# Attention after a fused layer: the next batch's x is split a batch ahead, its keys are projected within the last chunk's products and its values within its first scores

## What was changed

- Before batch 0 its projection stays as it was, but the split parts of x are also stored to DRAM (`hi_spill`, `lo_spill`), and the queries are loaded from there already split.
- During each chunk of batch b, one chunk of batch b+1 is loaded from `s_spill`, normalised (ScalarE), split (VectorE) and stored to the two spills. The preparation of queries on VectorE (`prep`) is gone, in the last batch too.
- The keys of batch b+1 (14 units of 6 matmuls) are projected between the products of the last chunk of batch b. They overwrite the keys of batch b, whose last scores are done by then.
- The values of batch b+1 (25 tiles of 6 matmuls, 256 columns each) are projected in PSUM's two output banks: 20 between the scores of chunk 0 of batch b+1, and 5 behind them. Their input is loaded in groups of four tiles, to the memory of `p_f`, `p_hi` and `p_lo`.

Cut to its core:

```diff
 AT_SPREAD, AT_SCALE, AT_ADD, AT_RESIDUAL = 4, 8, 12, 20
+AT_NORM, AT_SPLIT = 6, 9
+AT_NORM_LAST, AT_SPLIT_LAST = 3, 5
+
+
+T_ORDER = [2, 3, 4, 5, 6, 0, 1]
+LOADS = len(T_ORDER) + NCH - 2
+SKIPPED = len(T_ORDER) - 2
+T_UNITS = 2 * NCH
+VGROUP = 4
+VGROUPS = (NMT + VGROUP - 1) // VGROUP
+V_LATE = 20
+V_STEP = [4 + 4 * i // 5 for i in range(V_LATE)]
+AT_SPREAD_ONLY, AT_SCALE_ONLY = 2, 5
...
     x_v = x.rearrange("b (k p) h w -> b p k (h w)", p=PART)
+    hi_spill = nc.dram_tensor("hi_spill", (PART, HALVES, TOTAL), F32, kind="Internal").ap()
+    lo_spill = nc.dram_tensor("lo_spill", (PART, HALVES, TOTAL), F32, kind="Internal").ap()
...
     scores = place("scores", [PART, NMT, CHUNK])
+    xv_at = cursor[0]
     p_f = place("p_f", [PART, FRING, CHUNK])
     p_hi = place("p_hi", [PART, PRING, CHUNK], F32R)
     p_lo = place("p_lo", [PART, PRING, CHUNK], F32R)
+    vwide = VGROUP * PART
+    assert xv_at + 4 * HALVES * vwide * 4 <= cursor[0]
+    xv_hi, xv_lo = ([place(f"xv_{t}{i}", [PART, HALVES, vwide], F32R,
+                           at=xv_at + (2 * i + q) * HALVES * vwide * 4) for i in range(2)]
+                    for q, t in enumerate(("hi", "lo")))
     xq_hi = place("xq_hi", [PART, 2, HALVES, CHUNK], F32R)
     xq_lo = place("xq_lo", [PART, 2, HALVES, CHUNK], F32R)
-    xq_f = place("xq_f", [PART, 2, HALVES, CHUNK])
+    xn_at = cursor[0]
+    xn = place("xn", [PART, HALVES, CHUNK])
+    xn_lo = place("xn_lo", [PART, HALVES, CHUNK], F32R, at=xn_at)
+    xn_hi = place("xn_hi", [PART, HALVES, CHUNK], F32R)
...
+    def v_group(q):
+
+        first, last = q * VGROUP, min((q + 1) * VGROUP, NMT)
+        return MOFF[first], sum(MT[first:last])
+
+    def t_dst(t, u):
+
+        return t[:, u % 2, T_ORDER[u // 2] * CHUNK:(T_ORDER[u // 2] + 1) * CHUNK]
...
+            def load_query(b, at):
+
+                sp.wait_ge(xq_loaded, 2 * 16 * (LOADS * b + at))
+                n = b * NCH + (T_ORDER[at] if at < len(T_ORDER) else at - SKIPPED)
+                for t, spill in ((xq_hi, hi_spill), (xq_lo, lo_spill)):
+                    sp.dma_start(t[:, at % 2].bitcast(F32),
+                                 spill[:, :, n * CHUNK:(n + 1) * CHUNK]).then_inc(xq_loaded, 16)
+
+            def load_keys(b, at):
+                if at >= 2:
+                    sp.wait_ge(t_done, T_UNITS * (b - 1) + 2 * (at - 1))
+                load_query(b, at)
+
+            def load_values(b, q):
+
+                if q < 2:
+                    sp.wait_ge(pv_done, ONE + b * NCH * NMT)
+                    sp.wait_ge(sum_added, ONE + b * NCH * (NMT - 1))
+                else:
+                    sp.wait_ge(v_done, NMT * (b - 1) + (q - 1) * VGROUP)
+                at, w = v_group(q)
+                for t, spill in ((xv_hi, hi_spill), (xv_lo, lo_spill)):
+                    sp.dma_start(t[q % 2][:, :, 0:w].bitcast(F32),
+                                 spill[:, :, b * PIX + at:b * PIX + at + w])\
+                      .then_inc(xv_loaded[q % 2], 16)
+
+            def prepare(b, j):
+
+                n = b * NCH + j
+                if n > NCH:
+                    sp.wait_ge(xn_spilled, 2 * 16 * (n - NCH))
+                sp.dma_start(xn[:, :, :], s_spill[:, :, n * CHUNK:(n + 1) * CHUNK])\
+                  .then_inc(xn_loaded, 16)
+                sp.wait_ge(xn_split, n - NCH + 1)
+                for t, spill in ((xn_hi, hi_spill), (xn_lo, lo_spill)):
+                    sp.dma_start(spill[:, :, n * CHUNK:(n + 1) * CHUNK], t[:, :, :].bitcast(F32))\
+                      .then_inc(xn_spilled, 16)
...
+            def spill_piece(q):
+
+                sp.wait_ge(xp_split, q + 1)
+                w = PIECES[q]
+                for t, spill in ((xp_hi, hi_spill), (xp_lo, lo_spill)):
+                    sp.dma_start(spill[:, :, q * PIECE:q * PIECE + w],
+                                 t[q % 2][:, :, 0:w].bitcast(F32)).then_inc(xp_spilled[q % 2], 16)
+
+            for q, w in enumerate(PIECES):
+                if q >= 2:
+                    spill_piece(q - 2)
+                sp.dma_start(xp_f[q % 2][:, :, 0:w],
+                             s_spill[:, :, q * PIECE:q * PIECE + w]).then_inc(xp_loaded[q % 2], 16)
+            load_residual(0)
+            sp.wait_ge(xp_spilled[0], 2 * 16)
+            for at in range(SKIPPED, SKIPPED + 2):
+                load_query(0, at)
+            for q in range(len(PIECES) - 2, len(PIECES)):
+                spill_piece(q)
+            for i in range(2):
+                sp.wait_ge(xp_spilled[i], 2 * 2 * 16)
+
+            for b in range(BATCH):
+                following = b + 1 < BATCH
+                for j in range(NCH):
+                    if j + 2 < NCH:
+                        sp.wait_ge(qk_done, (b * NCH + j + 1) * NMT)
+                        load_query(b, SKIPPED + j + 2)
+                    elif following:
+                        sp.wait_ge(qk_done, (b * NCH + j + 1) * NMT)
+                        load_keys(b + 1, j + 2 - NCH)
+                    if following:
+                        prepare(b + 1, j)
+                    if following and j == NCH - 1:
+                        load_keys(b + 1, 2)
+                        load_keys(b + 1, 3)
+                    if j:
+                        store_out(b, j - 1)
+                        load_residual(b * NCH + j)
+                if following:
+                    sp.wait_ge(xn_spilled, 2 * 16 * (b + 1) * NCH)
+                    for at in range(4, len(T_ORDER)):
+                        load_keys(b + 1, at)
+                    for q in range(VGROUPS):
+                        load_values(b + 1, q)
+                        if q == 1:
+                            store_out(b, NCH - 1)
+                            load_residual((b + 1) * NCH)
...
+            def normalise(t, done):
+                for k in range(HALVES):
+                    A(t[:, k], t[:, k], ACT.Identity, bias=c1("bias4", 2)[:, k:k + 1],
+                      scale=c1("scale4", 2)[:, k:k + 1]).then_inc(done, 1)
+
+            def t_high(b, u):
+                act.wait_ge(t_done, T_UNITS * b + u + 1)
+                A(t_dst(t_hi, u), ps[:, u % SRING, 0:CHUNK], ACT.Copy).then_inc(t_hi_done, 1)
+
+            def v_high(b, i):
+                m = MT[i]
+                act.wait_ge(v_done, NMT * b + i + 1)
+                A(v_hi[0:m, i], ps[0:m, BANK_O + i % 2, 0:CIN], ACT.Copy).then_inc(v_hi_done, 1)
...
+                        act.wait_ge(xr_loaded, g * 16 + 16)
+                        normalise(x_res, xr_normed)
+                    if following and i == (AT_NORM if ahead else AT_NORM_LAST):
+                        act.wait_ge(xn_loaded, g * 16 + 16)
+                        normalise(xn, xn_normed)
+                    if following and not ahead and i % 2 == 0:
+                        t_high(b, i // 2)
+                if following and not ahead:
+                    t_high(b, T_UNITS - 1)
+                evac_out(g)
+
+            def scores_of(n, before):
                 for i in range(NMT):
-                    evac(b * NCH, i, b * NCH * NMT)
+                    evac(n, i, n * NMT)
+                    if before is not None:
+                        for v in range(V_LATE):
+                            if V_STEP[v] == i:
+                                v_high(before, v)
+                if before is not None:
+                    for v in range(V_LATE, NMT):
+                        v_high(before, v)
+
+            def batch(b, following):
                 with act.Fori(0, NCH - 1) as j:
-                    stage(b * NCH + j, True)
-                stage(b * NCH + NCH - 1, False)
+                    stage(b, j, True, following)
+                stage(b, NCH - 1, False, following)
+
+            for i in range(2):
+                act.wait_ge(xp_spilled[i], 2 * 2 * 16)
+            scores_of(0, None)
+            with act.Fori(0, BATCH - 1) as b:
+                batch(b, True)
+                scores_of((b + 1) * NCH, b)
+            batch(BATCH - 1, False)
...
-            def prep(g, slot):
-
...
+            def split(n):
+
+                dve.wait_ge(xn_normed, (n + 1) * HALVES)
+                copy(xn_hi[:, :, :], xn[:, :, :]).then_inc(xn_hi_done, 1)
+                dve.wait_ge(xn_hi_done, n + 1)
+                dve.tensor_tensor(xn_lo[:, :, :], xn[:, :, :], xn_hi[:, :, :].bitcast(F32),
+                                  ALU.subtract).then_inc(xn_split, 1)
+
+            def t_low(b, u):
+                dve.wait_ge(t_hi_done, T_UNITS * b + u + 1)
+                dve.tensor_tensor(t_dst(t_lo, u), ps[:, u % SRING, 0:CHUNK],
+                                  t_dst(t_hi, u).bitcast(F32), ALU.subtract).then_inc(t_lo_done, 1)
+
+            def v_low(b, i):
+                m = MT[i]
+                dve.wait_ge(v_hi_done, NMT * b + i + 1)
+                dve.tensor_tensor(v_lo[0:m, i], ps[0:m, BANK_O + i % 2, 0:CIN],
+                                  v_hi[0:m, i].bitcast(F32), ALU.subtract).then_inc(v_lo_done, 1)
...
```

(286 more changed lines are left out.)

235 lines of the change are left out of this document (38 added, 197 removed).

## What the kernel has to compute

```python
def _L1_conv_ref(x, Wq, Wk, Wv, gamma):
    B, C, H, W = x.shape
    N = H * W                      # 3136 pixels, C = 256
    xt = x.reshape(B, C, N)
    q = jnp.einsum('oc,bcn->bon', Wq, xt)
    k = jnp.einsum('oc,bcn->bon', Wk, xt)
    v = jnp.einsum('oc,bcn->bon', Wv, xt)
    energy = jnp.einsum('bon,bom->bnm', q, k)
    attn = jax.nn.softmax(energy, axis=-1)
    out = jnp.einsum('bcm,bnm->bcn', v, attn).reshape(B, C, H, W)
    return gamma * out + x
```

## Baseline

| what | value |
|---|---|
| time, median of 3 runs | 3152.05 us (3151.24 to 3152.94) |
| the profiled execution's own time | 3150.3 us, span 3147.9 us |
| TensorE matmul busy | 2820.2 us, 90% |
| VectorE busy | 2375.7 us, 75% |
| ScalarE, GpSimd busy | 1629.1 us, 1496.2 us |
| granted TensorE clock, whole span | 0.926 |
| one chunk with scores beside the products (1716.0 to 1779.8 us) | 63.8 us, TensorE busy 63.8, VectorE 49.8, clock 1.00 |
| a batch's projection (2092.0 to 2141.3 us) | 49.3 us, TensorE busy 38.3, VectorE 30.9, clock 0.90 |
| preparing a later chunk's queries on VectorE, within one chunk | scale 1.8, round 0.6, subtract 1.1 us |
| DMA | 114.03 MB, mean 36 GB/s |

### One profiled run, no edit

How to read it: one execution, slowest core, us unless ns; L and a number is a source line. 1 busy time by engine, 2 the same in 40 slices (tenths; PEclk the granted TensorE clock), 3 DMA queues, 4 the chain that set the end, 5 groups by cost and what they waited for, 6 DMA issues and landing times.

```text
span 3147.9 us, 48891 instructions
## 1 busy us (share of the span) xinstructions
PE 2820.2 (90%) x12817; PEld 2366.8 (75%) x12817; DVE 2375.7 (75%) x3527; ACT 1629.1 (52%) x2858; POOL 1496.2 (48%) x1010
## 2 busy tenths in 40 slices
PE   7996388888888699999789999979999988999997
PEld 3885255555555588899688999868998977899995
DVE  4318499999999567778757787775777786677777
ACT  4214333434342356666546666654666655566665
POOL 3000699999995024445504454431454451244455
PEclk8998588888886799999899999989999999999999
DMA  6000222222221200001110000020010002000010
GB/s 182 0 0 0 73 60 63 73 70 69 74 61 38 76 1 18 17 17 35 36 42 1 18 30 23 17 77 1 1 35 17 17 24 71 1 18 17 17 35 18
DMA packets 78318, 114.03 MB, mean 36 GB/s; under 512 B 18466, under 2 KB 75106, under 8 KB 78178
## 3 DMA queue, kind: packets, MB, share of 16 engines
q1 hardware_dynamic: 78210, 112.72, 12.0%
HBM read 66.61 MB, written 25.69 MB: 29 GB/s over the span
## 4 chain that ended last, share of the span: by engine, by line
PE 70%; issue 13%; DVE 11%; POOL 2%; ACT 1%; DVEq 1%; SPq 1%; DMA 1%; POOLq 0%; ACTq 0%
PE ps L1092 69%; DVE buf L937 5%; DVE p_lo L1017 2%; POOL buf L601 1%; DVE stats L923 1%; POOL p_sum L622 1%; ACT xp_f L721 1%; DVEq L930 0%; SPq L413 0%; PE ps L1283 0%; ACT p_hi L756 0%; DVE xp_hi L783 0%; ACT y_raw L678 0%; DVE p_f L1064 0%; DVE y_lo L879 0%
## 5 line engine op out<-in xcount | busy, mean ns | idle before, releaser
L622 POOL TENSOR_TENSOR p_sum<-p_f,p_sum 128x448 f32<-128x448 f32 (+1 forms) x644 | 768.9, 1194 | 663.7 <-DVE p_lo L1017 659.3
L1092 PE MATMUL ps<-staged,path_w 98*128 98x448 f32 x1792 | 571.8, 463 | 138.4 <-DVE buf L937 92.8
L937 DVE SCALAR_TENSOR_TENSOR buf<-ps,buf 128x896 f32<-128x896 f32 x616 | 620.1, 1077 | 44.4 <-PE ps L1092 35.8
L1092 PEld LDWEIGHTS ps<-staged,path_w 98*128 98x128 f32 x1792 | 381.2, 234 | 328.7 <-DVE buf L937 250.6
L1010 DVE TENSOR_TENSOR row_max<-ps,row_max 128x448 f32<-128x448 f32 (+1 forms) x644 | 399.0, 620 | 251.0 <-ACT scores L744 251.0
L756 ACT ACTIVATE p_hi<-p_f 128x448 fp32r<-128x448 f32 (+1 forms) x700 | 404.1, 577 | 335.3 <-PE ps L1092 329.4
L1092 PE MATMUL ps<-p_hi,v_hi 128*128 128x448 f32 (+1 forms) x1400 | 533.3, 381 | 46.8 <-DVE p_lo L1017 46.4
L601 POOL TENSOR_TENSOR buf<-buf,buf 128x896 f32<-128x896 f32 x252 | 531.3, 2108 | 50.7 <-ACT buf L706 33.8
L1017 DVE TENSOR_TENSOR p_lo<-p_f,p_hi 128x448 fp32r<-128x448 f32 (+1 forms) x700 | 539.5, 772 | 3.5 <-ACT p_hi L756 1.3
L1092 PE MATMUL ps<-xq_hi,t_hi 128*128 (+1 forms) x1400 | 529.9, 378 | 5.2 <-DVE v_lo L983 5.2
L1092 PE MATMUL ps<-p_lo,v_hi 128*128 128x448 f32 (+1 forms) x1400 | 518.1, 370 | 0.0
(11 more groups left out here) (145 smaller groups left out, 3035.3 us busy)
## 6 DMA issues: line engine op xcount, KB each, us to landing
xq_f<-s_spill SPq DMA_DIRECT2D x30, 448.0 KB, 4.5
x_ring<-in_x SPq DMA_DIRECT2D x28, 448.0 KB, 4.3
staged<-y_hi SPq DMA_DIRECT2D x224, 56.0 KB, 1.9
x_again<-in_x SPq DMA_DIRECT2D x28, 448.0 KB, 3.5
s_spill<-buf SPq DMA_DIRECT2D x28, 448.0 KB, 3.2
x_res<-s_spill SPq DMA_DIRECT2D x28, 448.0 KB, 4.2
out<-o_buf SPq DMA_DIRECT2D x28, 448.0 KB, 2.7
xp_f<-s_spill SPq DMA_DIRECT2D x12, 896.0 KB, 5.1
```

The source lines that it names most:

```text
L622: pool.tensor_tensor(p_sum[0:m, :], p_f[0:m, i % FRING], (p_f[0:m, 0] if i == 1 else p_sum[0:m, :]), ALU.add)\
L937: dve.scalar_tensor_tensor(acc, ps[:, s:s + 2, 0:CHUNK], 0.0, acc, ALU.max, ALU.add).then_inc(dve_read, 1)
L1092: return nc.tensor.matmul(out, lhsT, rhs, start=start, stop=stop)
```

## Expected

TensorE was taken to bound the steady chunks, so the gain lay in seams: 140.2 to 62.3 + 51.8 + 3 = 117.1 us, 69 over three. With 5 us for start and end, 3152 - 69 - 5 = 3078 us, range 3062 to 3098.

## Timing with the edit

Change in run time: -0.15%.

The changed kernel takes 3147.68 us (median of 20 runs, 3144.66 to 3152.74), the kernel before 3153.38 us in the same comparison. The ratio is 0.9985, with a 95% interval of 0.9979 to 0.9992: faster by 0.15%, about 4.7 us (0.0015 x 3153), where 74 us had been forecast.

What follows compares the result with a forecast made beforehand.

Steps and rivals of the forecast that it cites:

- VectorE sets the last chunk still: Last chunk of a batch: VectorE stays its bound, 55.2 - 3.5 + 1.9 + 8.7 = 62.3 us, with TensorE's 47.9 us beneath.
- other side: Last chunk and seams: key units, low parts and late loads lock each other; seams exceed 140.2 by 3 us, about 3160; slower 0.02.
- The next stretch is TensorE's: Scores behind the last chunk: TensorE sets them, scores 30.7 plus 150 value matmuls 21.1, so 51.8 us.
- 3 us for hand-overs and small stalls: In each seam: 3 us allowed for hand-overs and small stalls of the value loads.
- The steady chunks: Chunks with scores and products together: TensorE-bound at full clock, 63.8 us, and the change adds nothing to TensorE there.
- 2 us forecast for the start: First projection: no query load wait (about 4 us), but piece loads queue behind the spills; 2 us gained.
- 3 for the end: Final chunk: it loses its unused query preparation, 3 us gained.

## Review

### Why the forecast missed: the work was moved well, but two orders of instructions and a jump gave the time back

**The main cause.** A seam is the time from the start of a batch's last chunk to the first product of the next batch. The change took the projection, a stretch of about 50 us, out of each seam and spread its matmuls over the last chunk and the first scores. The seam from batch 1 to 2 still took 144.7 us, against 140.2 before, because TensorE, with its stream in fixed order, stood before operands that came late. Three faults did this, and with the three mended together the kernel took 3059.2 us instead of 3147.7. The largest is the order of SyncE's queue: it issued the loads of the split x for the key projections behind waits that have nothing to do with them. With those loads alone issued earlier the kernel took 3103.5 us; measured against the kernel before, that is 41 us more gain than the change alone gave.

**What the forecast had for a seam, and what it was.** 117.1 us were forecast and 144.7 measured. A key unit is one of the 14 pieces of the key projection, a value tile one of the 25 of the value projection.

| part | forecast | measured | what made the difference |
|---|---|---|---|
| last chunk with key units | 62.3 | 74.0 | x for key chunks loaded late |
| scores with all value tiles | 51.8 | 65.0 | low parts of values behind the maxima |
| hand-over | 3 | 5.75 | jump to the top of the batch loop |

With the three faults mended the seam took 113.6 us and the kernel 3059.2, which is below even the forecast of 3078. So the time that the forecast missed is in these faults.

**"VectorE sets the last chunk still": wrong.** The forecast took VectorE's work as the length of the last chunk and counted the loads of split x as hidden. In the changed kernel VectorE idles there for 24 us, and TensorE stands twice before a key unit, for 4.3 and 8.9 us. TensorE takes its stream in order, so the products of the chunk stand behind that key unit. The first late load was issued at 2051.2 us, because SyncE first waited for the split of the next batch's last chunk and issued its stores, though the two key units that had used the load's slot were done about 11 us before and its data had long been stored. The second, at 2076.6 us, stood behind the store of an output chunk, which waits for a GpSimd sum. Either load takes 5.2 to 5.4 us to land. Behind each wait TensorE also ran at half its clock (granted 0.50, which is 1.2 GHz) for some 3.3 and 5.3 us. The step that failed is this: loads of 5 us were taken as hidden without following the queue that issues them. The forecast had named late loads, but only as its unlikely other side.

Issued early, the loads brought the chunk to 60.8 us, close to the 62.3 forecast, but not for the forecast's reason. TensorE was then busy for 55.5 us of it and VectorE for 50.4. The forecast had given TensorE 47.9 us, since it counted 234 of the 261 matmuls in the stretch, and at full clock where 0.97 was granted. On VectorE's side it gave `p_lo` its old 1212 ns; in the changed chunk it took 942 ns, which over 23 instructions balances most of the key low parts (8.7 us, as forecast). So that the sum came out near is in part luck.

**"The next stretch is TensorE's", with 51.8 us: wrong by 13.2 us.** The forecast priced the scores of chunk 0 and all value matmuls as TensorE's work without a stop. TensorE was busy for 52.2 of the 65.0 us, near the forecast, and idle for the rest: 10.5 us of it waiting for `v_lo`, 1.4 us for the last maximum. That the busy time came out near is partly luck too. The price of 0.14 us for a value matmul was an average over 66 value matmuls and 18 wider key matmuls; value matmuls alone follow each other at 0.12 us, and the time saved by that went to six other matmuls in the stretch and to the tail of each run of matmuls, which the forecast left out. As to the wait: only two PSUM banks serve the values, so the value product after next needs the low part of this one. VectorE took that low part behind the running maximum of the next score tile, which waits for that tile's product and its eviction, and TensorE stood for up to 1.7 us at a time. With the low part taken ahead of the maximum the kernel gained 22 us more than by the change alone (3122.1 us). The forecast summed the engines' times and never followed the ring of two banks around.

**3 us for hand-overs and small stalls: short.** Two of three seams end in a stop in which no semaphore is awaited, 5.75 us here behind the last awaited low part (6.6 us of idle time for TensorE). The third seam, whose batch is written out behind the loop, has none, and with the batch loop written out on TensorE, ScalarE and VectorE all seams are without it: 3128.4 us, 16 us more gain than by the change alone, or 8 for each jump. In the kernel before, the jump stood at the head of the projection, where TensorE idled for 6.6 us anyway until x was loaded, normalised and split. That the change laid the jump bare by emptying that stretch is argued from this and was not tested by itself. During the stop the only DMA traffic was 5 packets of instructions. This fits the Trainium skill, "Runtime: NRT & Kernel Launch", section "Instruction fetch mechanics": a taken branch to code outside the loaded pages has to fetch it first. The same section of the Trainium skill gives a window of two pages, each of 256 instructions, and also gives TensorE's store as 2048 instructions. By the two pages an estimate is that the loop over chunks (about 620 matmuls and weight loads a turn) would stop too, which the traces contradict: TensorE is busy for 63.8 of 63.8 us in such a chunk. By the 2048 instructions an estimate is that the loop over chunks stays inside the store and the loop over batches does not (three chunks and the scores written out, over 2,300), and this agrees with the traces.

**The steady chunks, forecast as unchanged: nearly right.** Those beside a split took 64.0 to 64.5 us, before the change 63.8 to 64.3; the last batch, with no split beside it, 63.7 to 63.9. It is about 2 us in all.

**2 us forecast for the start and 3 for the end: about right in sum.** The start gave 5.2 us, since the load of unsplit queries (3.95 us ahead of the first piece) is gone and no store of split x stands in the chain, and the end 2.0. The first score tiles still follow the projection directly.

**The other side, 3160 us.** The forecast's way to a slower kernel named late loads and engines that lock each other step by step. Both did happen, and the first two seams did exceed those of before, by 4.6 and 3.0 us where 3 had been named; the third was 3.7 us shorter, and with the gains at the start and the end the kernel was slightly faster. Slower was given a chance of 2%, far too low for a mechanism that only needed one wait in the wrong place of one queue.

### What to carry to other kernels

When work is moved out of a stretch of its own into the gaps of another, the busy times say only what it can cost at best. Follow each piece it needs (the queue that issues its load, the bank it lands in, the engine order of what frees the bank) once around, and ask of every wait in that order whether it belongs to the piece. An engine's in-order stream turns any late operand into a stop for ready work behind it; and a stretch that is removed may have been hiding something else, perhaps a long jump.

### What the runs showed of the hardware

- A jump to the top of the batch loop costs TensorE 6.6 to 8.0 us of idle time where nothing hides it (six stops in three kernels), and 7.6 to 7.7 us of the way to the next chunk's maxima in the changed kernel, as the clock behind the stop is 0.50 for some 2.3 us. The loop over chunks, which also jumps, shows no stop.
- TensorE was busy at a granted clock of 1.00 ahead of two stops of 4.3 and 8.9 us. Over the stops the clock averaged 0.62 and 0.73, and it was 0.50 for 3.3 and 5.3 us behind them, then 0.96 to 1.00 again. Stops of 1.7 us and less in the scores left it at 1.00.
- The VectorE subtraction `p_lo`, all in SBUF, took 1212 ns in the last chunk before and 942 ns after the change with the same shape, beside a GpSimd sum of 1198 and 1199 ns. Why it is shorter no run here isolates; single instructions take from 0.6 to 1.6 us after the change, and up to 2.0 before.
